# Sliding-window attention of the last decoder layer with the keys on the partitions and a multiplied band in place of maxima and transposes

## The edit

The keys are on the partitions now: a score block is [128 keys, 256 queries], from the first query of the key tile on. Two copies of the keys are made, one with the odd heads' channels zero and one with the even heads'. Four matmuls with 32 input rows each work on four row groups of the array, and products and sums go to four column groups with 32 outputs each. Exponentials are taken without a maximum over four blocks at once, multiplied by a band of zeros and ones, and used as they are as the moving operand of the product with the values; the sums come from products with columns of ones. One loop runs over all 16 tiles of both sequences.

```diff
+def keys_by_parity(k, name, kT, keys, parity):
+    with k.nc.Block() as block:
+        @block.vector
+        def _(dve):
+            for c in range(CH):
+                dve.tensor_scalar(keys[:, c, 0], kT[:, c, :], parity[:, 0:1], None, ALU.mult)
+        @block.scalar
+        def _(act):
+            for c in range(CH):
+                act.activation(keys[:, c, 1], kT[:, c, :], ACT.Identity, scale=parity[:, 1:2])
+def banded(k, name, qT, keys, vp, ones, spread, band):
+    nc = k.nc
+    F = 4
+    NU = TT * CH
+    NPT = 3
+    wide = lambda kt: kt % TTB != TTB - 1
+    cols = lambda kt: 2 * P if wide(kt) else P
+    with k.sublayer(name) as (sb, sem):
+        prob = sb("prob", [P, NPT, CH, F, 2, 2 * P])
+        inv = sb("inv", [P, 2, P])
+        s_ready = [sem("s_ready_low"), sem("s_ready_high")]
+        p_ready, masked, right_used, sums_ready, held, inverted, spread_out, stored = (sem(n) for n in (
+            "p_ready", "masked", "right_used", "sums_ready", "held", "inverted", "spread_out", "stored"))
+        o_of = lambda t: k.ps[6 + t % 2][:, 0:C]
+        r_of = lambda t: k.ps[6 + t % 2][:, C:C + P]
+        b_of = lambda t: k.ps[6 + t % 2][:, C:2 * C]
+        pair_banks = lambda u, i: (4 * u + 2 * i) % 6
+        rights = lambda kt: sum(1 for t in range(kt) if wide(t))
+        with nc.Block() as block:
+            @block.tensor
+            def _(pe):
+                def scores(u):
+                    kt, c = u // CH, u % CH
+                    if u >= 1:
+                        pe.wait_ge(p_ready, 2 * u - 1)
+                    for e in range(2):
+                        for f in range(F):
+                            rows = slice(32 * f, 32 * f + 32)
+                            mm = pe.matmul(k.ps[(4 * u + f) % 6][:, ds(e * 2 * P, cols(kt))], keys[rows, c, e, ts(kt, P)], qT[rows, c, ds(kt * P, cols(kt))],
+                                           start=True, stop=True, tile_position=(32 * f, 0))
+                            if e == 1:
+                                mm.then_inc(s_ready[f // 2], 1)
+                def products(kt, side):
+                    t = kt + side
+                    first = side == 1 or t % TTB == 0
+                    if first and t >= 2:
+                        pe.wait_ge(stored, t - 1)
+                    for c in range(CH):
+                        if side == 0:
+                            pe.wait_ge(masked, 2 * (CH * kt + c + 1))
+                        for e in range(2):
+                            for of_sums in range(2):
+                                for f in range(F):
+                                    right = prob[:, kt % NPT, c, f, e, ts(side, P)]
+                                    part = slice(32 * f, 32 * f + 32)
+                                    if of_sums:
+                                        mm = pe.matmul(r_of(t)[part, :], ones[:, 2 * c + e, :], right, start=False,
+                                                       stop=side == 0 and c == 1 and e == 1, tile_position=(0, 32 * f), skip_group_check=True)
+                                    else:
+                                        mm = pe.matmul(o_of(t)[part, ts(c, P)], vp[:, kt, 2 * c + f // 2, e, :], right, start=first and c == 0 and e == 0,
+                                                       stop=side == 0 and e == 1, tile_position=(0, 32 * f), skip_group_check=True)
+                                    if side == 0 and c == 1 and e == 1:
+                                        mm.then_inc(sums_ready, 1)
+                    if side == 1:
+                        mm.then_inc(right_used, 1)
+                def spread_sums(t):
+                    pe.wait_ge(inverted, t + 1)
+                    pe.wait_ge(held, t + 1)
+                    for c in range(CH):
+                        mm = pe.matmul(b_of(t)[:, ts(c, P)], spread[:, c, :], inv[:, t % 2, :], start=True, stop=True, skip_group_check=True)
+                    mm.then_inc(spread_out, 1)
+                scores(0)
+                scores(1)
+                for kt in range(TT + 1):
+                    if 2 * kt + 2 < NU:
+                        scores(2 * kt + 2)
+                    if kt >= 1:
+                        if wide(kt - 1):
+                            products(kt - 1, 1)
+                        spread_sums(kt - 1)
+                    if 2 * kt + 3 < NU:
+                        scores(2 * kt + 3)
+                    if kt < TT:
+                        products(kt, 0)
+            @block.scalar
+            def _(act):
+                def exponentials(u):
+                    kt, c = u // CH, u % CH
+                    for i in range(2):
+                        act.wait_ge(s_ready[i], 2 * (u + 1))
+                        if i == 0 and kt >= NPT:
+                            act.wait_ge(sums_ready, 8 * (kt - NPT + 1))
+                            if rights(kt - NPT + 1):
+                                act.wait_ge(right_used, rights(kt - NPT + 1))
+                        b = pair_banks(u, i)
+                        src = k.psum[:, b:b + 2, :].rearrange("p f (e n) -> p f e n", e=2)[:, :, :, 0:cols(kt)]
+                        act.activation(prob[:, kt % NPT, c, 2 * i:2 * i + 2, :, 0:cols(kt)], src, ACT.Exp).then_inc(p_ready, 1)
+                def hold(t):
+                    act.wait_ge(sums_ready, 8 * (t + 1))
+                    act.copy(qT[:, :, ts(t, P)], o_of(t).rearrange("p (c q) -> p c q", c=CH)).then_inc(held, 1)
+                exponentials(0)
+                exponentials(1)
+                for kt in range(TT):
+                    for u in (2 * kt + 2, 2 * kt + 3):
+                        if u < NU:
+                            exponentials(u)
+                    hold(kt)
+            @block.vector
+            def _(dve):
+                def mask(u):
+                    kt, c = u // CH, u % CH
+                    for i in range(2):
+                        dve.wait_ge(p_ready, 2 * u + i + 1)
+                        x = prob[:, kt % NPT, c, 2 * i:2 * i + 2].rearrange("p f e n -> p (f e) n")[:, :, 0:cols(kt)]
+                        dve.tensor_tensor(x, x, band[:, 0:cols(kt)].unsqueeze(1).broadcast_to([P, 4, cols(kt)]), ALU.mult).then_inc(masked, 1)
+                def invert(t):
+                    dve.wait_ge(held, t + 1)
+                    if t >= 2:
+                        dve.wait_ge(spread_out, t - 1)
+                    dve.reciprocal(inv[:, t % 2, :], r_of(t)).then_inc(inverted, 1)
+                def store(t):
+                    dve.wait_ge(spread_out, t + 1)
+                    x = qT[:, :, ts(t, P)]
+                    dve.tensor_tensor(x, b_of(t).rearrange("p (c q) -> p c q", c=CH), x, ALU.mult).then_inc(stored, 1)
+                mask(0)
+                mask(1)
+                for kt in range(TT + 1):
+                    if 2 * kt + 2 < NU:
+                        mask(2 * kt + 2)
+                    if kt >= 1:
+                        store(kt - 1)
+                    if 2 * kt + 3 < NU:
+                        mask(2 * kt + 3)
+                    if kt < TT:
+                        invert(kt)
...
+
 def sliding_attention(k):
     w = lambda n: k.inp[f"L3_attn_{n}"]
@@ -1319,54 +1474,35 @@
             return st.enter_context(k.nc.sbuf_tensor(f"L3a_{n}", shape, F32))
         out = OutWeights(k, *st.enter_context(k.sublayer("L3a_out")), w("Wproj"))
         qT = sb("qT", [P, CH, N])
-        kpad = sb("kpad", [P, CH, B, P + T])
-        v = sb("v", [P, B, (TTB + 1) * KV * D])
-        identb = st.enter_context(k.nc.sbuf_tensor("L3a_identb", [P, P], BF16))
-        maskb = st.enter_context(k.nc.sbuf_tensor("L3a_maskb", [P, TTB * WIN], BF16))
-        wkv = sb("wkv", [P, CH, 2 * KV * D])
+        keys = sb("keys", [P, CH, 2, N])
+        vp = sb("vp", [P, TT, KV, 2, 32])
+        ones, spread, band = sb("ones", [P, 4, 32]), sb("spread", [P, CH, P]), sb("band", [P, 2 * P])
         with ExitStack() as inner:
             def tmp(n, shape):
                 return inner.enter_context(k.nc.sbuf_tensor(f"L3a_{n}", shape, F32))
-            mask = tmp("mask", [P, TTB, WIN])
+            wkv, parity = tmp("wkv", [P, CH, 2 * KV * D]), tmp("parity", [P, 2])
             kT, wk4 = tmp("kT", [P, CH, N]), tmp("wk4", [P, CH, KV, REP, D])
             cos, sin, rotate = tmp("cos", [P, T]), tmp("sin", [P, T]), tmp("rotate", [P, P])
-            load_all(k, "L3a_load", [(wkv[:], by_rows(w("Wkv"))), (mask[:].rearrange("p j n -> p (j n)"), k.inp["c_window_mask"]),
-                                     (cos[:], k.inp["c_cos"]), (sin[:], k.inp["c_sin"]), (rotate[:], k.inp["c_rotate"])])
+            load_all(k, "L3a_load", [(wkv[:], by_rows(w("Wkv"))), (cos[:], k.inp["c_cos"]), (sin[:], k.inp["c_sin"]), (rotate[:], k.inp["c_rotate"]),
+                                     (parity[:], k.inp["c_parity_col"]), (band[:], k.inp["c_band"]),
+                                     (ones[:].rearrange("p s n -> p (s n)"), k.inp["c_sum_rows"]),
```

(44 more changed lines are left out.)

## What the kernel has to compute

```python
q = (x @ Wq.T)                       # 16 heads of 16
k, v = split(x @ Wkv.T)              # 4 heads of 16, each shared by 4 query heads
q = q / (norm(q) + 1e-6)             # per head
k = k / (norm(k) + 1e-6)
q, k = rope(q), rope(k)
s = q @ k.T * 16 ** -0.5             # allowed: 0 <= query - key < 128
p = softmax(where(allowed, s, -inf))
x = layernorm(x + (p @ v) @ Wproj.T)
```

## The kernel as it stood

| | before |
|---|---|
| time, median of 3 runs | 6529.22 us |
| profiled execution, own time | 6516.99 us |
| its span | 6515.2 us |
| granted TensorE clock over the span, share of full | 0.763 |
| PE busy | 3937.2 us (60%) |
| DVE busy | 3313.1 us (51%) |
| ACT busy | 1264.3 us (19%) |
| scores of the touched attention (L682), first to last start | 5354.4 to 5684.1 us |

### Its profile

One profiled execution on the slowest core, in us unless ns is written; L12 is line 12 of the kernel. 1 busy time (PEld: TensorE's weight loads), 2 busy tenths in 40 slices (PEclk: granted clock), 3 DMA queues, 4 the chain that ended last, 5 costly groups with the idle time before them and its releaser, 6 DMA issues. The chain is left out here.

```text
span 6515.2 us, 66963 instructions
## 1 busy us (share of the span) xinstructions
PE 3937.2 (60%) x19756; PEld 2704.8 (42%) x19756; DVE 3313.1 (51%) x10293; ACT 1264.3 (19%) x3725; POOL 796.7 (12%) x628
## 2 busy tenths in 40 slices
PE   4631011110127849966987854887986669968897
PEld 1210000000003548844876431764544338835675
DVE  1239999999964821123655777442000254444443
ACT  1100000000002602222001644331111113412221
POOL 0011212112100020011331000310002212200000
PEclk7865555555567969977667875886988779989999
DMA  1021111101100034420000000000003300000000
GB/s 55 30 72 23 23 31 31 31 20 27 31 15 15 2 145 181 179 75 7 0 7 9 3 18 4 5 6 33 0 17 126 79 4 4 1 12 2 1 0 27
DMA packets 233860, 219.95 MB, mean 34 GB/s; under 512 B 178816, under 2 KB 213193, under 8 KB 229002
## 3 DMA queue, kind: packets, MB, share of 16 engines
q1 hardware_dynamic: 219402, 117.48, 6.5%
q0 software_dynamic: 14208, 99.63, 4.3%
HBM read 174.06 MB, written 42.99 MB: 33 GB/s over the span
## 5 line engine op out<-in xcount | busy, mean ns | idle before, releaser
L3018 PE MATMUL psum<-L0s_read,L0s_pick 128*32 128x512 f32 x256 | 147.5, 741 | 1337.9 <-POOL L0s_read L2996 1337.9
L3018 PEld LDWEIGHTS psum<-L0s_read,L0s_pick 128*32 128x32 f32 x256 | 32.3, 132 | 1453.1 <-issue 1453.1
L3050 DVE TENSOR_TENSOR L0s_t<-L0s_hist,L0s_jin 128x64 f32<-128x64 f32 x1024 | 319.2, 312 | 90.3 <-POOL L0s_add L2987 27.8
L3051 DVE TENSOR_TENSOR L0s_t<-L0s_hist,L0s_jin 128x64 f32<-128x64 f32 x1024 | 321.2, 314 | 0.0
L3030 ACT ACTIVATE L0s_out<-psum 32x512 f32<-32x512 f32 x32 | 18.8, 587 | 1508.1 <-PE psum L3018 1508.1
L2128 PE MATMUL psum<-L0f_xc,L0f_w 128*128 128x256 f32 x1344 | 300.0, 381 | 9.1 <-DMA L0f_w<-in_L_ffn_experts,L0f_experts 9.1
L3057 DVE TENSOR_TENSOR L0s_t<-L0s_jin,L0s_ts 128x64 f32<-128x64 f32 x1024 | 296.8, 290 | 0.0
L2128 PEld LDWEIGHTS psum<-L0f_xc,L0f_w 128*128 128x128 f32 x1344 | 255.0, 191 | 43.5 <-issue 9.4
L3055 DVE TENSOR_TENSOR L0s_t<-L0s_t,L0s_add 128x64 f32<-128x64 f32 x1024 | 272.7, 266 | 0.0
L3059 DVE TENSOR_TENSOR L0s_hist<-L0s_t 128x64 f32<-128x64 f32 x1024 | 249.9, 244 | 35.3
L2987 POOL TENSOR_TENSOR L0s_add<-L0s_jin,L0s_kin 128x1024 f32<-128x1024 f32 x64 | 158.1, 2499 | 850.1 <-DMA L0s_kin<-L0a_rows_r 850.1
(11 more groups left out here) (810 smaller groups left out, 9052.3 us busy)
## 6 DMA issues: line engine op xcount, KB each, us to landing
L2f_w<-in_L_ffn_eW POOLq DMA_DIRECT2D x16, 1024.0 KB, 8.5
L0s_jin<-L0a_rows_decay SPq DMA_DIRECT2D x64, 128.0 KB, 3.0
L0s_jin<-L0a_rows_akn SPq DMA_DIRECT2D x64, 128.0 KB, 3.2
L0s_jin<-L0a_rows_kn SPq DMA_DIRECT2D x64, 128.0 KB, 3.4
L0s_jin<-L0a_rows_v SPq DMA_DIRECT2D x64, 128.0 KB, 3.2
L0f_slot_rows<-L0f_slots_zero SPq DMA_DIRECT2D x6, 1024.0 KB, 8.7
L0f_x<-L0f_slot_rows SPq DMA_DIRECT2D x24, 256.0 KB, 9.6
L0f_out_rows<-L0f_y SPq DMA_DIRECT2D x24, 256.0 KB, 9.8
```

The lines of the kernel that those rows point to most:

```text
L3018: mm = pe.matmul(k.ps[half][:BH, :], pick[:], read[:, ts(half, HALF), c, :], start=c == 0, stop=c == KD - 1)
L3050: dve.tensor_tensor(t_a[:], prev, row(1), ALU.mult).then_inc(step, 1)
L3051: dve.tensor_tensor(t_b[:], prev, row(0), ALU.mult).then_inc(step, 1)
```

## On the chip

Run time went down by 3.9%.

| | before | after |
|---|---|---|
| time, median | 6534.89 us (4 runs, 6528.36 to 6542.91) | 6286.17 us (4 runs, 6274.77 to 6288.13) |
| ratio of times | | 0.9614, 95% interval 0.9597 to 0.963 |
| profiled execution, own time | 6516.99 us | 6286.64 us |
| its span | 6515.2 us | 6284.9 us |
| touched attention: first score to first output projection | 5354.4 to 5702.9: 348.5 us | 5359.3 to 5472.6: 113.3 us |

The account below looks back on a forecast made before the run. TensorE bounds the touched attention before; after, TensorE and VectorE are nearly even: 7.7 us a tile, 123 us, plus 5 us fill, against 350 us saves 222 us. Layout gives 8 us; 6529 - 230 is 6299, forecast 6298 us, range 6265 to 6350.

Parts of the forecast that it names:

- TensorE sets the pace before: Touched attention before: TensorE busy 163 of 173 us, so the 16 tiles take about 350 us, some 21.5 us each.
- 64 products of 32 outputs at 0.06 us each: TensorE in the touched attention after: four column groups work at once, so a tile's 64 matmuls cost 3.7 us.
- 16 score matmuls in 2.5 to 4 us a tile: TensorE in the touched attention after: row-group matmuls over 256 columns take 2.5 to 4 us, weight loads perhaps not fully overlapped.
- VectorE nearly even with TensorE, 6.3 to 6.7 us: Touched attention after, per tile: VectorE's band products, reciprocal and store take 6.3 to 6.7 us, TensorE 6.7 to 8 us.
- 5 us to fill the loop: Touched attention loop after: filling it takes 5 us on top of 123 us for the tiles.
- The layout work ahead of the loop, 8 us: Before the attention loop: memset and padding copies go out, parity copies come in, saving some 8 us more.
- The way to the other side, groups that run one after another, over 22 us a tile: Touched attention after: row and column groups run serially, over 22 us a tile, kernel about 6540 us; same 0.02, slower 0.01.

## Afterwards

### Why the prediction was right

The forecast was 6298 us in a range of 6265 to 6350 us, faster; the kernel took 6286.17 us against 6534.89 us before. The forecast saving was 230 us, the measured one 248.7 us. The main cause of the 248.7 us is TensorE's work in the touched attention: it held the pace before and after, and a tile of 128 queries went from about 21.5 to 6.5 us, which shortened the attention loop from 348.5 to 113.3 us. That it could shrink so far hangs on the four column groups and four row groups of the array that multiply at once: with all products sent to one column group and nothing else changed, the loop took 155.6 us longer; with all scores sent to one row group it took 140.4 us longer.

- **TensorE sets the pace before: right.** It was busy 163 of 173 us in the kernel before. With the row maxima alone taken out of the kernel before, VectorE's work halved, the time stayed (ratio 0.9994, 0.9984 to 1.0003) and the loop lost 5.9 of 348.5 us. ScalarE's 124.8 us of waiting for maxima was time that nobody needed; removing the maxima is worth next to nothing by itself.
- **64 products of 32 outputs at 0.06 us each: right.** They took 0.055 us, four at once; the price was read from the same form in the layer-0 cross attention. With one column group they took 0.218 us. The Trainium skill, "TensorEngine Tiling (Array Packing)", section Theoretical Speedup, gives up to 4x where a dimension is at most 32; the 0.218 us against 0.055 us here are 4.0x and agree with it.
- **16 score matmuls in 2.5 to 4 us a tile: too high.** The timeline of the layer-0 attention showed only two row groups at once (0.79 us for two), and the weight loads were taken as partly exposed. Measured are 2 x 1.07 = 2.1 us, with loads and matmuls of all four groups overlapping. With all scores sent through one row group, eight took 3.69 us and the loop 253.7 us.
- **VectorE nearly even with TensorE, 6.3 to 6.7 us: the size right, the weight wrong.** VectorE needs 6.2 us a tile, but with the band multiplication left out the loop got only 1.0 us shorter. The prediction added about 1 us a tile for hand-overs between two even engines and came to 7.7 us a tile; the tile took 6.5 us with PE busy 96.7 of 98.3 us, so there are hardly any. The scores are issued ahead of the products that need them, which probably hides them; no run changed that.
- **5 us to fill the loop: too low.** Its start took 11.7 us at a granted clock of 0.50, of which the four times eight scores in it would have taken 4.3 us at 1.07 us each, and its end took 3.3 us. This miss and the one on the tile went opposite ways, so the prediction's 128 us for the whole loop stood only 15 us above the 113.3 us measured.
- **The layout work ahead of the loop, 8 us: too low.** The stretch from the rotation to the first score went from 22.8 to 5.5 us. The prediction counted the zeroing (6.9 us) and the copies; it left out that the first scores before waited for constants to be loaded and for GpSimd to stage the queries after them. The zeroing of the new value tile, 3.5 us, was not in the sum either, so the net gain was 13.8 us.
- **The way to the other side, groups that run one after another, over 22 us a tile: rightly put as the risk.** All products in one column group cost 155.6 us, and all scores in one row group some 78 us at full clock (an estimate from 3.69 against 1.07 us for eight of them); 113.3 + 156 + 78 is 347 us, as long as the 348.5 us before. Both together weren't run. By this estimate, leaving out the masks and the transposes would have brought nothing by itself had the groups not overlapped.

### What to carry to other kernels

When TensorE fills the stage, count its matmuls by columns streamed and by how many groups of the array run at once; a long wait of another engine in such a stage, such as ScalarE's 124.8 us here, promises nothing. Take the price of a packed matmul from the start-to-start times of the same form elsewhere in the trace, not from the mean of one (280 ns here, at a pace of 55 ns). Order packed products so that neighbours lie in different column groups: four in a row for one group cost 70 us here.

### What the hardware showed

- **Order within the groups matters less than expected, and differently.** With the two score matmuls of a row group one behind the other, eight took 1.09 us instead of 1.07 us. In that trace the second matmuls of all four groups run at once: their last records start at 5381.03, 5381.04, 5381.05 and 5381.07 us, though the first of them stands second in the program and the last stands eighth. Four products in a row for one column group took 0.116 us each instead of 0.055 us, where strict order with only neighbours overlapping would give 13 x 0.218, an estimate of 2.8 us for 16, against 1.87 us measured. It looks as if a few later matmuls of other groups can start past one that waits for its own group; how many wasn't measured, and why the rows lose nothing and the columns half isn't known. The Trainium skill, "TensorE: Matmul & The Clock Gate", section The mechanism, has matmuls start and end strictly in program order, with which only three neighbouring pairs of the eight scores could overlap and they would take about 5 x 0.46, an estimate of 2.3 us (0.46 us is what one took with all in one row group). The measured 1.09 us don't fit that, and the measurement decides.
- **A PE that is busy without a gap can be at the lower clock.** With scores through one row group PE was busy 50.00 of 50.00 us at a granted clock of 0.69, switching between its two levels, 1.2 and 2.4 GHz; with products through one column group it stood at 1.00 from 5370 to 5600 us. Each of the 16 falls inside that loop lies in, or less than 1 us behind, a run of score matmuls with 32 of 128 input rows one after another; one is at 5408.06 us, at the end of the scores from 5404.51 to 5408.20 us. And the clock first rose 43 us after the loop's start, against 16 us in the kernel after. That these matmuls are the cause isn't shown, since no run changed them alone. By difference some 62 of the 140.4 us are the clock's, so packing four row groups seems to have given more here than its overlap.
- **The clock moved elsewhere for no reason in the code.** The layer-1 cross attention, which isn't touched, was about 15 us longer in the profiled execution after: the starts of its matmuls at L1018 stretch over 165.0 us instead of 149.8 us. That is most of the 19 us by which the difference of the spans, 230.3 us, falls short of what the change gave. The kernel before, then after:

```profile
core 0: us, PE busy (x) PEld busy (x) DVE busy (x) ACT busy (x) POOL busy (x), PEclk, DMA share, GB/s
3680.00:3720.00 40.00, 34.45 (x471) 21.51 (x475) 38.61 (x51) 34.87 (x151) 0.00 (x0) 1.00 0.01 2
3720.00:3760.00 40.00, 34.45 (x500) 21.74 (x495) 38.61 (x51) 35.86 (x157) 0.00 (x0) 1.00 0.01 2
3760.00:3795.00 35.00, 29.25 (x414) 18.87 (x412) 30.93 (x41) 28.98 (x124) 0.00 (x0) 0.95 0.01 2
```

```profile
3680.00:3720.00 40.00, 33.69 (x464) 21.16 (x462) 38.64 (x50) 35.73 (x156) 0.00 (x0) 1.00 0.01 2
3720.00:3760.00 40.00, 35.76 (x412) 22.07 (x415) 34.33 (x47) 32.08 (x139) 0.00 (x0) 0.84 0.01 2
3760.00:3812.00 52.00, 47.18 (x514) 30.09 (x514) 36.84 (x46) 34.75 (x143) 0.00 (x0) 0.70 0.01 2
```

  From 3680 to 3720 us both stand at 1.00; then only the second falls, to 0.84 and 0.70, with the same instructions. It doesn't come from the change: the profiled executions of the kernel before without maxima and of the kernel after without the band show the same 165 us, all the others 149.6 to 149.8 us. What set it off isn't known.
